# Layer norm statistics by VectorE's aggregation instruction, and two loops of VectorE written out

### What does this kernel compute?

```python
def _layernorm(x, axis=-1, eps=1e-5):
    m = jnp.mean(x, axis=axis, keepdims=True)
    v = jnp.var(x, axis=axis, keepdims=True)
    return (x - m) / jnp.sqrt(v + eps)
...
    # layer 0: attention, 4 heads of 128
    h = jnp.maximum(_layernorm(x, axis=-1), 0.0)
    x = x + _L0_gnn_ref(h, adj, adj, L0_gnn_W, L0_gnn_a_self, L0_gnn_a_neighs)
    # layer 1: the mean of the first 64 neighbours, and two products of 512x512
    h = jnp.maximum(_layernorm(x, axis=-1), 0.0)
    x = x + _L1_gnn_ref(h, adj, L1_gnn_W_nb, L1_gnn_b_nb, L1_gnn_W_line, L1_gnn_b_line, 64)
```

### Which lines change?

The statistics of a row come from one instruction as two groups (mean, and sum of squared deviations, of each half of the elements). Before, four instructions put the groups together; now one aggregation gives mean and variance, so the scales in the root (1/C to 1) and in the bias (-0.5 to -1) change with it. VectorE's loops of stages A and C2 are written out for all 26 units, with constants in their waits.

```diff
@@ -201,8 +201,6 @@
         cap = sb("cap", [P, 1], F32)
         stats = sb("stats", [P, 2, 6], F32)
         both = sb("both", [P, 2, 2], F32)
-        gap = sb("gap", [P, 2, 2], F32)
-        cvar = sb("cvar", [P, 2], F32)
         std = sb("std", [P, 2], F32)
         rstd = sb("rstd", [P, 2], F32)
         nbias = sb("nbias", [P, 2], F32)
@@ -268,8 +266,6 @@
         s_apad = sem("adj_pad_rows_zeroed")
         s_cpad = sem("adj8_b_pad_column_zeroed")
         s_bn = sem("bn_stats_done")
-        s_gap = sem("mean_gap_done")
-        s_gap2 = sem("mean_gap_squared")
         s_mv = sem("variance_done")
         s_std = sem("std_done")
         s_rstd = sem("rstd_done")
@@ -394,6 +390,11 @@
                 for s in range(2):
                     body(i, s, False, i == Q - 1 and s == 1)
 
+        def unrolled(body):
+            for i in range(Q):
+                for s in range(2):
+                    body(i, s, i == 0 and s == 0, i == Q - 1 and s == 1)
+
         def early(i):
             return isinstance(i, int) and i == 0
 
@@ -613,8 +614,8 @@
         def _(act):
             def std_(i, s, base):
                 act.wait_ge(s_mv, i * 2 + s + (base + 1))
-                nc.scalar.activation(std[:, s:s + 1], cvar[:, s:s + 1], ACT.Sqrt, bias=eps[:, 0:1],
-                                     scale=1.0 / C).then_inc(s_std, 1)
+                nc.scalar.activation(std[:, s:s + 1], both[:, s, 1:2], ACT.Sqrt, bias=eps[:, 0:1],
+                                     scale=1.0).then_inc(s_std, 1)
 
             def relu(i, s, base, src, semaphores):
 
@@ -802,14 +803,7 @@
                 if base or not early(i):
                     dve.wait_ge(s_hn, t + (base - 1))
 
-                nc.vector.tensor_tensor(both[:, s, :], stats[:, s, 1:3], stats[:, s, 4:6], ALU.add)
-                nc.vector.tensor_tensor(gap[:, s, 0:1], stats[:, s, 1:2], stats[:, s, 4:5], ALU.subtract) \
-                  .then_inc(s_gap, 1)
-                dve.wait_ge(s_gap, t + (base + 1))
-                nc.vector.scalar_tensor_tensor(out=gap[:, s, 1:2], in0=gap[:, s, 0:1], scalar=C / 4,
-                                               in1=gap[:, s, 0:1], op0=ALU.mult, op1=ALU.mult).then_inc(s_gap2, 1)
-                dve.wait_ge(s_gap2, t + (base + 1))
-                nc.vector.tensor_tensor(cvar[:, s:s + 1], both[:, s, 1:2], gap[:, s, 1:2], ALU.add).then_inc(s_mv, 1)
+                nc.vector.bn_aggr(both[:, s, :], stats[:, s, :]).then_inc(s_mv, 1)
 
             def coefs(i, s, base):
 
@@ -817,7 +811,7 @@
                 dve.wait_ge(s_std, t + (base + 1))
                 nc.vector.reciprocal(rstd[:, s:s + 1], std[:, s:s + 1]).then_inc(s_rstd, 1)
                 dve.wait_ge(s_rstd, t + (base + 1))
-                nc.vector.scalar_tensor_tensor(out=nbias[:, s:s + 1], in0=both[:, s, 0:1], scalar=-0.5,
+                nc.vector.scalar_tensor_tensor(out=nbias[:, s:s + 1], in0=both[:, s, 0:1], scalar=-1.0,
                                                in1=rstd[:, s:s + 1], op0=ALU.mult, op1=ALU.mult).then_inc(s_coef, 1)
 
             def copy_half(i, g, b, offset, of, to):
@@ -872,7 +866,7 @@
             dve.wait_ge(s_wl16, 2)
             nc.vector.scalar_tensor_tensor(out=wa16[:, 1, :, :], in0=wa, scalar=WS, in1=wa16[:, 0, :, :],
                                            op0=ALU.mult, op1=ALU.subtract).then_inc(s_wl16, 2)
-            in_pairs(dve, stage_a, peel=2)
+            unrolled(stage_a)
             dve.wait_ge(s_hsh, 1)
             nc.vector.scalar_tensor_tensor(out=hsum16[:, 1, :, :], in0=ps[:, 0, :].rearrange("p (k n) -> p k n", k=KT),
                                            scalar=XS / N, in1=hsum16[:, 0, :, :], op0=ALU.mult, op1=ALU.subtract) \
@@ -1103,7 +1097,7 @@
                     leaky_z(*prv(i, s))
 
             dve.wait_ge(s_bl, HALVES)
-            in_pairs(dve, stage_c2, peel=2)
+            unrolled(stage_c2)
             leaky_z(Q - 1, 1)
             for s in range(2):
                 y_low(Q - 1, s)
```

### Where does the old version spend its time?

One profiled execution on the slowest core, in us unless ns is written; L12 is line 12 of the kernel. 1 busy time (PEld: TensorE's weight loads), 2 busy tenths in 40 slices (PEclk: granted clock), 3 DMA queues, 4 the chain that ended last, 5 costly groups with the idle time before them and its releaser, 6 DMA issues.

```text
span 1134.6 us, 27288 instructions
## 1 busy us (share of the span) xinstructions
PE 1068.3 (94%) x11386; PEld 766.9 (68%) x11386; DVE 756.6 (67%) x1112; ACT 255.7 (23%) x509; POOL 106.2 (9%) x97
## 2 busy tenths in 40 slices
PE   7999888699999999999998988999999999999998
PEld 5555678699899999899998974444444444444443
DVE  6888687688888888889687889999831212121212
ACT  6888566410202020200001013333300000000000
POOL 2333000100000000000000013444310000000000
PEclk9999999899999999999999998999999999999999
DMA  6887477600000000000000012222111111111111
GB/s 223 292 282 263 161 263 263 214 1 0 32 0 31 0 31 0 31 0 31 1 1 29 0 49 75 93 91 84 66 65 47 48 46 47 47 51 43 47 46 38
DMA packets 30396, 88.75 MB, mean 78 GB/s; under 512 B 3232, under 2 KB 5392, under 8 KB 30347
## 3 DMA queue, kind: packets, MB, share of 16 engines
q1 hardware_dynamic: 26603, 81.23, 21.5%
q10 hardware_dynamic: 3744, 6.82, 1.6%
HBM read 74.36 MB, written 13.68 MB: 78 GB/s over the span
## 4 chain that ended last, share of the span: by engine, by line
PE 66%; DVE 15%; DMA 9%; issue 5%; ACT 4%; DVEq 1%; SPq 0%; POOL 0%; ACTq 0%; POOLq 0%
PE ps L1354 26%; PE ps L1246 12%; PE ps L1244 12%; PE ps L1247 11%; DMA slots<-in_adj_dram 5%; DMA aux<-in_x_dram 3%; DVE stats L800 2%; DVE gap L809 2%; ACT slots L706 2%; DVE slots L981 2%; DVE work L915 1%; DVE work L1083 1%; DVE slots L1075 1%; DVE both L805 1%; PE ps L1162 1%
## 5 line engine op out<-in xcount | busy, mean ns | idle before, releaser
L915 DVE SCALAR_TENSOR_TENSOR work<-work,words,adjT 128x1664 f32<-128x1664 f32 x208 | 405.4, 1951 | 67.7 <-PE ps L1247 64.4
L1354 PE MATMUL ps<-slots,adjT 128*128 128x512 f16 x1352 | 294.6, 379 | 0.0
L1244 PE MATMUL ps<-slots,work 128*128 (+1 forms) x1352 | 241.5, 221 | 14.1 <-ACT slots L706 9.2
L1244 PE MATMUL ps<-work 128*128 (+1 forms) x1352 | 243.6, 222 | 9.5 <-DVE work L915 9.2
L1246 PE MATMUL ps<-work 128*128 (+1 forms) x1352 | 242.0, 225 | 0.0
L1247 PE MATMUL ps<-work 128*128 (+1 forms) x1352 | 241.4, 221 | 0.0
L1354 PEld LDWEIGHTS ps<-slots,adjT 128*128 128x128 fp8e4 x1352 | 130.0, 96 | 164.5
L1246 PE MATMUL ps<-slots,work 128*128 (+1 forms) x1352 | 240.0, 224 | 0.0
L1247 PE MATMUL ps<-slots,work 128*128 (+1 forms) x1352 | 239.5, 220 | 0.0
L1118 DVE SCALAR_TENSOR_TENSOR work<-ps,rcnt,work 128x512 f32<-128x512 f32 x26 | 19.5, 751 | 232.2 <-PE ps L1354 232.2
L1244 PEld LDWEIGHTS ps<-slots,work 128*128 128x128 bf16 x1352 | 133.0, 98 | 17.9 <-issue 13.0
(11 more groups left out here) (139 smaller groups left out, 1148.6 us busy)
## 6 DMA issues: line engine op xcount, KB each, us to landing
slots<-in_adj_dram SPq DMA_DIRECT2D x25, 896.0 KB, 4.6
slots<-in_adj_dram SPq DMA_DIRECT2D x25, 767.5 KB, 5.0
z_rows<-work ACTq DMA_DIRECT2D x26, 256.0 KB, 2.0
work<-z_rows SPq DMA_DIRECT2D x26, 256.0 KB, 2.7
aux<-in_x_dram SPq DMA_DIRECT2D x25, 256.0 KB, 3.9
work<-in_x_dram SPq DMA_DIRECT2D x25, 256.0 KB, 2.7
out_dram<-work SPq DMA_DIRECT2D x25, 256.0 KB, 2.0
work<-r_rows SPq DMA_DIRECT2D x7, 832.0 KB, 4.3
```

Source lines behind the costliest of these rows:

```text
L915: nc.vector.scalar_tensor_tensor(out=Pt[:, s, :], in0=R[:, c, :], scalar=words[:, 1, h, ds(i + s * Q, 1)], in1=adjT[:, ds(i, 1), c * CW:(c ...
L1244: nc.tensor.matmul(acc(c, m), p_hi, high, start=(fst and m % TPB == 0), stop=False, skip_group_check=True)
L1354: ins = nc.tensor.matmul(ps[:, s, :], edges, y16[:, 0:H, j // 2 + j % 2 * Q, part, :], start=(j == 0 and part == 0), stop=(j == NT - 1 and ...
```

### How long did it take before?

| | |
|---|---|
| time, median of 3 (lowest, highest) | 1137.54 us (1136.51, 1138.97) |
| the profiled execution: its time, its span | 1136.41 us, 1134.6 us |
| TensorE matmul, weight load busy | 1068.3 us (94%), 766.9 us (68%) |
| VectorE busy, instructions | 756.6 us (67%), 1112 |
| ScalarE, GpSimd busy | 255.7 us (23%), 106.2 us (9%) |
| GB/s in the first four slices of 28 us | 223, 292, 282, 263 |
| chain that ended last | TensorE 66%, VectorE 15%, DMA 9%, issue 5%, ScalarE 4% |

### Did it help?

Change in run time: -1.2%.

The changed kernel took 1124.34 us, the median of 4 runs (1121.75 to 1127.33), beside 1138.26 us (1136.51 to 1139.91) for the kernel before, with one run more than in its table. The ratio is 0.9879, 95% interval [0.9849, 0.9908]: it is faster, by 10 to 17 us. The two profiled executions have spans of 1134.6 and 1122.8 us, 11.8 us apart; that difference is the one that traces can explain.

The account below looks back on a forecast made before the run. The prediction took the DMA's limit to bound the first stage's gain and TensorE's gap the product stage's, with VectorE held up by GpSimd as the gap's cause. Sum: 1137.5 - 2.5 - 4.5 = 1130.5 us, range 1125.5 to 1136.

Parts of the forecast that it names:

- Faster, and mostly by stage C2.: Whole kernel: faster, chance 0.78, with 4.5 us from the product stage and 2.5 us from the first.
- The hold by GpSimd.: Product stage: the squaring takes 1.03 us, where the same shape takes 0.16, held up until GpSimd's addition ends.
- At worst the next instruction is held up instead.: Product stage: the hold passes to the instruction after the aggregation, saving only about 0.17 us a unit, 4 us over 24.
- TensorE's gap caps the gain at 0.3 us a unit, 7 us; 4.5 us taken.: Product stage: transposes start some 0.4 us late; the gap caps the gain near 0.3 us a unit; 4.5 us taken.
- Stage A, 2.5 us under the DMA's limit.: Adjacency load and transpose stage: some 0.4 us back per unit, half mostly meeting the DMA's limit; 2.5 us in all.
- The 292: First stage: GB/s of the table's best slice, against 281 moved; a costless VectorE could give only about 4%, 3.6 us.
- a ring: First stage: x load, statistics, relu, next x load; half of the 0.4 us a unit lies on it.
- Written-out code worth little.: VectorE's written-out loops: they drop a few register instructions, worth little.
- The way to slower, code fetches.: 52 units of VectorE code fetched beside full DMA queues: stalls some 0.3 us a first-stage unit, about 1141 us; slower 0.08.
- The sum.: Whole kernel: 2.5 us from the first stage and 4.5 us from the product stage, taken off 1137.5 us, giving 1130.5.

### Why was the prediction right in the cause and too small in the size?

The main cause of the gain: in the product stage (C2) VectorE set the pace, at 5.90 us a unit, because an instruction on one column that reads two tensors from SBUF, the squaring of the statistics, started inside a GpSimd addition in every unit but the stage's first few and lasted until that ended, 1.03 us instead of 0.16. Without this hold VectorE's unit is shorter than TensorE's, and the stage runs at TensorE's 5.617 us. The number that shows it: with as many small instructions as before, but none with two inputs from SBUF, the stage took 141.6 us, as after the change (141.5), and 150.5 us before; the kernel took 1126.8 us beside 1135.9. Taking the hold away is enough, but it isn't the only way, as VectorE's whole unit, and not the hold, is what has to fall below TensorE's. With the difference and the square put back behind the aggregation in the changed kernel, the square lasted 1.10 us in every steady unit, yet the stage took 143.1 us, since VectorE's unit had come down to 5.65 us by shorter statistics and written-out loops.

- **Faster, and mostly by stage C2.** Right. The stage gave 9.1 of the 11.8 us between the two profiles, stage A 2.8.
- **The hold by GpSimd.** Right. The one-column square lasts 1.03 us in the kernel before, 1.03 with the loops alone written out, and 1.10 when it is put back behind the aggregation, each time to the end of GpSimd's addition. The Trainium skill, "SBUF — State Buffer", SBUF: two separate sides, says that VectorE instructions with two SBUF inputs and GpSimd instructions that read SBUF share a pair of ports, which one holds for its whole instruction while the other blocks. The trace agrees: the square (two inputs from SBUF) waits, while the statistics, the reciprocal, the aggregation, and an instruction with one input in PSUM and one in SBUF (0.69 us inside an addition) don't.
- **"At worst the next instruction is held up instead."** It didn't happen. The next instruction reads PSUM and SBUF, and it starts inside the addition at its usual 0.69 us. The prediction took 4.5 us, near this case (4 us) and not near TensorE's cap (7 us). The timeline of the kernel before speaks against this case: the first instruction behind the aggregation that reads two tensors from SBUF is the bias; it started at 741.63 us, where GpSimd's addition had ended at 740.07.
- **TensorE's gap caps the gain at 0.3 us a unit, 7 us; 4.5 us taken.** This is the step that failed. The cap per unit was right: the 22 steady units went from 5.90 to 5.617 us, 0.28 each, 6.2 us. But the whole of it was won, not two thirds, and the cap left out the start of the stage. There the first three intervals, in which the pipeline fills, went from 20.7 to 17.9 us, 2.9 us more. The first of them gave 2.0 us (9.74 to 7.78): TensorE waits there for one row of VectorE instructions, from the multiply-add ahead of the statistics to the bias, and that took 5.29 us before and 3.27 after. The first addition of the statistics had lasted 1.08 us and the bias 0.72, both inside GpSimd additions; after, the aggregation took 0.18 and the bias 0.40. The third gave 0.9 us (8.24 to 7.36). TensorE has no gap in it in either kernel, but its products start 0.43 us apart for a while instead of 0.215: ten of them before, eight after, where the granted clock is down. So the term of 4.5 us measured 9.1.
- **Stage A, 2.5 us under the DMA's limit.** It gave 2.8 us between the profiles, of which 0.8 us had come before the first eviction and 2.0 us in the stage; the DMA rate rose from 281 to 285 GB/s. The 292 that the prediction took as the limit isn't one, as the best slice of the page after has 297. The chain there moved from the x loads (37% of 40 to 104 us) to the adjacency loads (62%), in line with a ring shortened until the next limit. It moved so in every kernel with the aggregation (53% to 72%) and not with the loops alone written out (35% on the x loads). The time wasn't isolated: with the loops alone written out, the stage was as short (96.7 us beside 96.6 after and 98.6 before).
- **Written-out code worth little.** Right beside the aggregation: 1124.3 us with and without. On its own it gave 0.3% (1132.6 beside 1135.9 us), 0.10 us a unit of stage C2, since there VectorE still set the pace.
- **The way to slower, code fetches.** Nothing of it: the two instruction queues moved 36 and 13 packets before, 36 and 14 after, and VectorE's idle time in the groups of both stages is put down to DMA, ScalarE and TensorE.
- **The sum.** 2.5 + 4.5 = 7 us stood against 11.8 us in the profiles. The medians lie 13.9 us apart, with 10 to 17 us as the interval; the kernel before had 1138.3 us in that comparison and 1135.9 us in the later one, so some 2 us of the 13.9 may be the spread of its runs.

### What carries over to other kernels?

In this kernel an instruction on one column took 0.16 us on its own and 1 us when it read two tensors from SBUF while GpSimd added two tiles: look for VectorE instructions whose duration far exceeds their shape, and see whether their end is the end of a GpSimd instruction. Before sizing a gain, find the next engine's pace in start-to-start times (a "98% busy" TensorE had 5% to give), take the whole gap to it once the slower engine drops below it, and add what a shorter latency gives where the pipeline fills. A hold within the slack is nearly free: beside the aggregation in written-out loops, the same stretched instruction cost 0.03 us a unit.

### What did the runs show of the hardware?

- The aggregation (128x6 to 128x2, fp32) takes 0.18 us, and that also inside GpSimd additions; the four instructions that it replaces take 0.62 us from the first start to the last end where nothing holds them up (4.65 to 5.27 us in the profile before).
- The hold took in different VectorE instructions by where they fell: 1.08 us for an addition of two columns, 0.72 us for a fused multiply of one, 1.03 to 1.10 us for the square, always to the end of GpSimd's addition. Statistics over 512 elements, a memset and reciprocals of one column were not stretched.
- The hold also seems to work the other way round: GpSimd's addition that starts at 744.22 us, while VectorE's multiply-add ahead of the statistics reads two tensors from SBUF (743.86 to 744.60), takes 1.43 us, and the next one of the same shape 1.18. No run isolates this.
- The granted clock of TensorE fell after it had waited at the start of stage C2. In the profile before, the mean clock was 0.72 in 680 to 690 us (5.54 of 10 us busy) and 0.94 in the next 10; after, 0.83 in 678 to 688 us (7.56 busy) and 1.00 in the next. These are means of full speed (2.4 GHz), with the products 0.215 us apart, and its half (1.2 GHz), with 0.43 us. With the aggregation alone, loops kept, it stayed at 1.00 there, with 6.6 of 10 us busy in 678 to 688 us; the third interval was then 7.12 us, with a wait of 1.3 us for ScalarE in it. By this comparison the fall cost the changed kernel about 0.2 us of that interval (7.36).
